# Graph attention with residual and layer norm: the score matmuls move from split float32r to plain float32, in two batches on column halves, with raw x kept on chip and attend placed between the two v halves

## What was changed

`yt` holds four chunks of y in plain float32 instead of two chunks in split form, and VectorE no longer makes a low part of y. The raw x^T of a group has a tile of its own, `xt_raw`, that all eight loads of the next group fill after the second score batch; x is split from there. A score matmul multiplies raw x by y in plain float32, 64 columns of one graph by the 64 of the same graph, and writes that graph's 64 partitions: eight matmuls per chunk again, in two batches of 32, after y chunk 4 and after the first half of v of tile 0. The softmax reads one compact tile. `v_split` has one slot per half, so attend of tile t-1 stands between the two halves of v of tile t, in every group. On ScalarE and VectorE the splits of the next x come after the split of the second half of v, and gather and residual come before it.

```diff
-        yt = place("yt", [P, 2, TILES, 2, P], f32r, c0 + 16 * KIB)
+        yt = place("yt", [P, 4, TILES * P], f32, c0 + 16 * KIB)
         rows_a = place("rows_a", [P, D], f32, c0 + 24 * KIB)
         rows_b = place("rows_b", [P, D], f32, c0 + 28 * KIB)
         xt_lo = place("xt_lo", [P, C, TILES * P], f32r, c0 + 32 * KIB)
 
 
-        v_split = place("v_split", [P, 2, 2, D], f32r, c0 + 48 * KIB)
-
-        landing = place("landing", [P, 2, 4, P], f32)
-        rows_c = place("rows_c", [P, D], f32)
-
-        attn = place("attn", [P, TILES, 2, 2, NODES], f32r)
+        v_split = place("v_split", [P, 2, 2, H], f32r, c0 + 48 * KIB)
+        rows_c = place("rows_c", [P, D], f32, c0 + 56 * KIB)
+
+        xt_raw = place("xt_raw", [P, TILES, 2, 4, P], f32)
+
+        attn = place("attn", [P, TILES, 2, 2, NODES], f32r, c0 + 60 * KIB)
+        g0 = top[0]
         gathered = place("gathered", [P, 2, D], f32)
+        wv_land = place("wv_land", [P, 2, H], f32, g0)
...
-        score_sum = psum[:, 2:4, :].rearrange("p b (t n) -> p (b t) n", t=2)
+        score_sum = psum[:, 2, :TILES * NODES].rearrange("p (t n) -> p t n", t=TILES)
...
+            def land_x(g):
+
+                wait(sp, scores_done, g * 2)
+                for t in range(TILES):
+                    for part in range(2):
+                        sp.dma_start(xt_raw[:, t, part, :, :], x_t[g, t, part]).then_inc(x_landed[t][part], 16)
...
             def group(g, before, more):
-                if more:
-                    land_x(g + 1, 0)
                 if before:
                     store_rows(g - 1, 2)
                     store_rows(g - 1, 3)
                 for t in (0, 1, 3):
                     load_rows(g, t)
                 if more:
-                    land_x(g + 1, 1)
-                    land_x(g + 1, 2)
+                    land_x(g + 1)
                 store_rows(g, 0)
                 load_rows(g, 2)
                 if more:
-                    land_x(g + 1, 3)
                     sp.wait_ge(edge_ready, g + 1)
                     sp.dma_start(adj_int[:, :, :], adj_t[g + 1]).then_inc(adj_loaded, 16)
...
-            def scores(g, oc):
-
-                if oc == 0:
+            def scores(g, half):
+
+                if half == 0:
                     wait(pe, scores_read, g * 1)
-                pe.wait_ge(y_lo_ready, g * 8 + (oc + 1))
-                for t in range(TILES):
-                    r = slice(t * P, t * P + P)
-                    y_both = yt[:, oc % 2, t, :, :].rearrange("p s n -> p (s n)")
-
-                    nc.tensor.matmul(score_sum[:, t, :], xt_hi[:, oc, r], y_both,
-                                     start=(oc == 0 and t % 2 == 0), stop=False, skip_group_check=True)
-                    last = nc.tensor.matmul(score_sum[:, t, :], xt_lo[:, oc, r], y_both,
-                                            start=False, stop=(oc == C - 1 and t % 2 == 1), skip_group_check=True)
+                for oc in range(4 * half, 4 * half + 4):
+                    pe.wait_ge(y_ready, g * 8 + (oc + 1))
+                    for t in range(TILES):
+                        for rows_b in GRAPHS:
+                            last = nc.tensor.matmul(score_sum[rows_b, t, :], xt_raw[:, t, half, oc % 4, rows_b],
+                                                    yt[:, oc % 4, t * P + rows_b.start:t * P + rows_b.stop],
+                                                    start=(oc == 0 and t == 0), stop=(oc == C - 1 and t == TILES - 1),
+                                                    skip_group_check=True)
                 last.then_inc(scores_done, 1)
 
...
-                                                v_split[:, t % 2, b, o], start=True, stop=True)
+                                                v_split[:, h, b, :], start=True, stop=True)
                     last.then_inc(attended_done, 1)
 
             def group(g, before, more):
@@ -347,21 +333,18 @@
                 y(g, 1)
                 if before:
                     attend(g - 1, TILES - 1)
+                for oc in range(2, 5):
+                    y(g, oc)
                 scores(g, 0)
-                for oc in range(2, C):
+                for oc in range(5, C):
                     y(g, oc)
-                    scores(g, oc - 1)
                 v(g, 0, 0)
-                scores(g, C - 1)
+                scores(g, 1)
                 v(g, 0, 1)
                 for t in range(1, TILES):
                     v(g, t, 0)
-                    if not more and t == TILES - 1:
-                        attend(g, t - 1)
-                        v(g, t, 1)
-                    else:
-                        v(g, t, 1)
-                        attend(g, t - 1)
+                    attend(g, t - 1)
+                    v(g, t, 1)
 
...
-                act.wait_ge(landed[part], land_count(g, t, part))
-                high(xt_hi[:, 4 * part:4 * part + 4, t * P:t * P + P], landing[:, part, :, :])\
-                    .then_inc(land_hi_split, 1)
+                act.wait_ge(x_landed[t][part], g * 16 + 16)
+                high(xt_hi[:, 4 * part:4 * part + 4, t * P:t * P + P], xt_raw[:, t, part, :, :])\
+                    .then_inc(x_hi_split, 1)
...
-                if h == 0:
-                    wait(act, attended_done, g * 8 + (2 * t - 2))
+                wait(act, attended_done, g * 8 + (2 * t - 1 + h))
                 for b, rows_b in enumerate(GRAPHS):
-                    high(v_split[rows_b, t % 2, b, h * H:(h + 1) * H], proj[h][rows_b, :]).then_inc(v_hi_ready, 1)
+                    high(v_split[rows_b, h, b, :], proj[h][rows_b, :]).then_inc(v_hi_ready, 1)
...
             def group(g, before, more):
                 for oc in range(C):
                     act.wait_ge(y_done, g * 8 + (oc + 1))
-                    wait(act, scores_done, g * 8 + (oc - 1))
-                    high(yt[:, oc % 2, :, 0, :], proj[oc % 2].rearrange("p (t n) -> p t n", t=TILES))\
-                        .then_inc(y_hi_ready, 1)
+                    if oc % 4 == 0:
+                        wait(act, scores_done, g * 2 + oc // 4)
+                    high(yt[:, oc % 4, :], proj[oc % 2]).then_inc(y_ready, 1)
                     if not before:
                         wv_high(2 * oc)
                         wv_high(2 * oc + 1)
@@ -430,19 +410,15 @@
                         gather(g - 1, TILES - 1)
                 for t in range(TILES):
                     v_high(g, t, 0)
-                    if more:
-                        act.wait_ge(xt_front_free, g * TILES + (t + 1))
-                        x_high(g + 1, t, 0)
-                        act.wait_ge(v_done, g * 8 + (2 * t + 2))
-                        x_high(g + 1, t, 1)
-                    if not more and t == TILES - 1:
+                    if t > 0:
                         gather(g, t - 1)
                     v_high(g, t, 1)
+                    if more:
+                        x_high(g + 1, t, 0)
+                        x_high(g + 1, t, 1)
                     if t == 0:
                         act.wait_ge(shifted, g + 1)
                         nc.scalar.activation(score[:, :, :], score[:, :, :], ACT.Exp).then_inc(exp_done, 1)
-                    elif more or t < TILES - 1:
-                        gather(g, t - 1)
 
...
-                dve.wait_ge(scores_done, g * 8 + 8)
-                for s in GRAPHS:
-                    last = nc.vector.tensor_copy(score[s, :, :], score_sum[s, :, P + s.start:P + s.stop])
-                last.then_inc(softmax_step, 1)
+                dve.wait_ge(scores_done, g * 2 + 2)
+                dve.wait_ge(edge_ready, g + 1)
+                nc.vector.scalar_tensor_tensor(score[:, :, :].rearrange("p t n -> p (t n)"),
+                                               score_sum[:, :, :].rearrange("p t n -> p (t n)"), 0.0,
+                                               edge[:, :, :].rearrange("p t n -> p (t n)"),
+                                               ALU.max, ALU.mult).then_inc(scores_read, 1)
+                dve.wait_ge(scores_read, g + 1)
+                nc.vector.reduce_max(peak[:, :], score[:, :, :], X).then_inc(softmax_step, 1)
                 step(g, 1)
...
-                    dve.wait_ge(y_hi_ready, g * 8 + (oc + 1))
-                    low(yt[:, oc % 2, :, 1, :], proj[oc % 2].rearrange("p (t n) -> p t n", t=TILES),
-                        yt[:, oc % 2, :, 0, :]).then_inc(y_lo_ready, 1)
...
                     v_low(g, t, 0)
                     if t == 0:
                         softmax_shift(g)
+                    if t > 0:
+                        residual(g, t - 1)
                     if t >= 2:
                         normalise(g, t - 2)
+                    v_low(g, t, 1)
+                    if t == 0:
+                        softmax_finish(g)
                     if more:
                         x_low(g + 1, t, 0)
                         x_low(g + 1, t, 1)
-                    early = not more and t == TILES - 1
-                    if early:
```

(82 more changed lines are left out.)

## The program it belongs to

```python
# x: (128, 64, 1024) f32, adj: (128, 64, 64) int32, weights: (1024, 1024) f32
output = einsum('bni,io->bno', x, weight)
q = einsum('bni,io->bno', x, wq)
k = einsum('bni,io->bno', x, wk)
alpha = einsum('bno,bmo->bnm', q, k)
alpha = maximum(alpha, 0.0) * (adj != 0)
alpha = softmax(alpha, axis=1)
out = layernorm(x + einsum('bnm,bmo->bno', alpha, output), axis=-1)
```

## Where the time went without the edit

| | |
|---|---|
| median of the runs | 1686.69 us |
| span of the profiled execution | 1685.7 us |
| TensorE matmul busy | 1667.2 us (99%) |
| VectorE busy / ScalarE busy | 836.6 us (50%) / 656.7 us (39%) |
| granted TensorE clock, 100 to 200, 850 to 950, 1500 to 1600 us | 1.00 |
| chain that ended last | PE 98%, DVE 1%, issue 1% |
| score matmuls (L309, L311), 128x256 | x512 each, 282 and 283 ns of one |
| large matmuls (L255 to L257), 128x512 | x2048 each, 389 to 390 ns of one |
| ScalarE copy to `v_split`, 64x512 | 593 ns, two per half of v |
| ScalarE copy to `xt_hi` / VectorE subtract to `xt_lo`, 128x512 | 631 ns / 689 ns |
| VectorE normalise of a tile, 128x1024 | 805 to 814 ns |
| VectorE subtract to `v_split`, 64x512 | 689 ns, two per half of v |

### Its profile

One profiled execution on the slowest core, in us unless ns is written; L12 is line 12 of the kernel. 1 busy time (PEld: TensorE's weight loads), 2 busy tenths in 40 slices (PEclk: granted clock), 3 DMA queues, 4 the chain that ended last, 5 costly groups with the idle time before them and its releaser, 6 DMA issues.

```text
span 1685.7 us, 21596 instructions
## 1 busy us (share of the span) xinstructions
PE 1667.2 (99%) x7808; PEld 1397.8 (83%) x7808; DVE 836.6 (50%) x1456; ACT 656.7 (39%) x1105; POOL 35.4 (2%) x69
## 2 busy tenths in 40 slices
PE   8999999999999999999999999999999999999997
PEld 7888888888888888888888888888888888888885
DVE  5224717355371735537173553717355371735536
ACT  5222615234161523516152351615335161533515
POOL 0000000000000000000000000000000000000000
PEclk9999999999999999999999999999999999999998
DMA  5112212113021210302121030212103021220301
GB/s 215 38 63 100 91 51 88 65 35 118 12 90 50 85 68 30 123 12 90 50 84 68 25 128 12 90 50 81 72 25 128 12 90 50 78 75 25 115 1 63
DMA packets 46102, 115.66 MB, mean 69 GB/s; under 512 B 5120, under 2 KB 7168, under 8 KB 46080
## 3 DMA queue, kind: packets, MB, share of 16 engines
q1 hardware_dynamic: 46080, 115.36, 19.5%
HBM read 81.79 MB, written 33.55 MB: 68 GB/s over the span
## 4 chain that ended last, share of the span: by engine, by line
PE 98%; DVE 1%; issue 1%; ACT 0%; DMA 0%; POOLq 0%; POOL 0%; SPq 0%; DVEq 0%
PE psum L255 29%; PE psum L256 29%; PE psum L257 29%; PE psum L311 4%; PE psum L309 4%; PE psum L341 3%; ACT gathered L416 0%; DMA raw_wk<-wk_t 0%; DVE rows_a L555 0%; DVE stats L558 0%; DVE v_split L454 0%; DVE rows_b L572 0%; DVE rows_c L572 0%; DVE wk_lo L454 0%; DVE rows_b L555 0%
## 5 line engine op out<-in xcount | busy, mean ns | idle before, releaser
L255 PE MATMUL psum<-xt_hi,m_hi 128*128 128x512 f32 x1024 | 399.6, 390 | 0.0
L256 PE MATMUL psum<-xt_lo,m_hi 128*128 128x512 f32 x1024 | 399.5, 390 | 0.0
L255 PE MATMUL psum<-wv_hi,xt_hi 128*128 128x512 f32 x1024 | 398.8, 389 | 0.0
L256 PE MATMUL psum<-wv_lo,xt_hi 128*128 128x512 f32 x1024 | 398.7, 389 | 0.0
L257 PE MATMUL psum<-xt_hi,m_lo 128*128 128x512 f32 x1024 | 398.3, 389 | 0.0
L257 PE MATMUL psum<-wv_hi,xt_lo 128*128 128x512 f32 x1024 | 398.3, 389 | 0.0
L454 DVE TENSOR_TENSOR yt<-psum,yt 128x512 fp32r<-128x512 f32 x128 | 88.5, 691 | 495.8 <-ACT yt L373 491.3
L416 ACT ACTIVATE gathered<-psum 64x512 f32<-64x512 f32 x512 | 303.4, 593 | 10.4 <-PE psum L341 1.5
L373 ACT ACTIVATE yt<-psum 128x512 fp32r<-128x512 f32 x128 | 76.5, 597 | 569.6 <-PE psum L257 569.2
L454 DVE TENSOR_TENSOR v_split<-psum,v_split 64x512 fp32r<-64x512 f32 x256 | 176.3, 689 | 104.1 <-ACT v_split L373 99.0
L257 PEld LDWEIGHTS psum<-xt_hi,m_lo 128*128 128x128 f32 x1024 | 192.3, 188 | 40.7
(11 more groups left out here) (47 smaller groups left out, 1030.6 us busy)
## 6 DMA issues: line engine op xcount, KB each, us to landing
landing<-x_t SPq DMA_DIRECT2D x128, 256.0 KB, 2.7
rows_a<-x SPq DMA_DIRECT2D x32, 512.0 KB, 3.6
out<-rows_a SPq DMA_DIRECT2D x32, 512.0 KB, 2.7
rows_b<-x SPq DMA_DIRECT2D x16, 512.0 KB, 4.7
rows_c<-x SPq DMA_DIRECT2D x16, 512.0 KB, 4.0
out<-rows_b SPq DMA_DIRECT2D x16, 512.0 KB, 2.8
out<-rows_c SPq DMA_DIRECT2D x16, 512.0 KB, 3.0
raw_wq<-wq_t SPq DMA_DIRECT2D x16, 256.0 KB, 8.2
```

Of the source, the lines that this page charges most:

```text
L255: nc.tensor.matmul(dst, left[0], right[0], start=first, stop=False)
L256: nc.tensor.matmul(dst, left[0], right[1], start=False, stop=False)
```

## Expected

TensorE was taken to bound the kernel, so its matmul time and every new wait count in full: 1687 + 80 (boundary) + 30 (attend) - 10 (score matmuls), about 1787 us, range 1732 to 1850.

## On the chip

Slower: a run takes 5.5% more time than it did.

The kernel after takes 1780.57 us (median of four runs, 1778.99 to 1780.83) against 1686.62 us before: 1.0554 times the time, 95% interval 1.0541 to 1.0567, or 94 us more.

The account below looks back on a forecast made before the run.

Parts of the forecast that it names:

- the chain behind the first half of v of tile 3: Group's boundary: next y waits for tile 3's split x, 11.7 us against TensorE's 6.4; about 5.3 us, 15 times, 80 us.
- attend of tile 0 waiting for the attention weights: Weights ready just before 854.9 us, now slightly later, v(1,0) ends at 853.3: 1.9 us, 16 times, 30 us.
- the price of a score matmul: The 1024 score matmuls in plain float32: taken as about 0.11 us each against 0.12 before, a saving of 10 us.
- both bounds: Score matmuls in four passes: about the same cost if column halves do not overlap; half, saving 61 us, if fully overlapped.
- The lowered clock: TensorE's clock after the new waits: would add to the forecast sum, no size given.
- the boundary wait: TensorE at the group's boundary, waiting for the next group's split x of tile 3: about 5.3 us, 15 times, 80 us.
- The strongest way to faster: Column halves overlap fully, saving 61 us; boundary wait only 2.6 us (40 us in all), attend waits for nothing: 1666 us.

## Afterwards

### Why the prediction was right, and where its terms were off

The change made the kernel 94 us slower, and the main cause is the order of work on ScalarE and VectorE at the end of a group: the split of tile 3's next x came behind gather, residual, normalise and the split of v. TensorE waited 80.4 us for it in 15 groups, and the y matmuls took 36 us more, 34 of them by running at half clock behind these waits. With the splits of the next x and of the second half of v of tile 3 put ahead of gather and residual, and everything else of the change kept, the kernel took 1662.2 us; with the order of tile 3 alone put into the kernel before, it took 1796.2 us against 1686.4.

- The prediction laid the chain behind the first half of v of tile 3 end to end (copy, gather and residual, normalise, two subtracts: 11.7 us against 6.4 us of TensorE work) and gave a wait of 5.3 us in 15 groups, 80 us. Measured: 5.2 to 5.6 us each, 80.4 us in all.
- It gave 1.9 us in 16 groups, 30 us, for attend of tile 0 waiting for the attention weights. Measured: 1.55 us in 15 groups, 23.2 us, and 0.8 us in the last, which has no next x to copy. It gave two reasons, and both held: attend now comes before the second half of v of tile 1, and two copies of x stand ahead of the exponential. With the exponential put ahead of the copies the wait fell to 0.87 us, 12.9 us in all, and the kernel from 1662.2 to 1651.3 us. The copies were therefore worth 0.7 us a group and not their full 1.15 us, as VectorE was still splitting the second half of v of tile 0; the rest comes with attend's place.
- The mis-sized term is the price of a score matmul, taken as 0.11 us and a saving of 10 us. It was 0.063 us, 57 us saved. The prediction had both bounds: the old price of 0.12 us if the two column halves do not overlap, half of it if they overlap fully; the step that failed is that it took a price next to the first. The trace shows the second. In one half alone a matmul costs 0.117 us; alternating, the halves start their records 7 ns apart and work side by side. With four matmuls in a row in one half, where the next block still starts before the last one is done, it was 0.082 us each, 83.9 us in all. With one matmul of 128 by 128 in place of two of 64 by 64 it was 0.218 us, 111.6 us in all, against 121.8 us before the change. So plain float32 and the skipped blocks bring some 10 us at most by themselves, and most of the 57 us is the overlap. A run with no overlap at all was not made; the 0.117 us is read from the stretches where one half works alone.
- The lowered clock was named as an addition and given no time. It cost 34 us. It came behind the boundary waits, with plain float32 matmuls (waits of 5.2 to 5.6 us) and without them (4.7 us); behind the 1.55 us waits of attend the clock stayed up, since the run that kept only those had its y matmuls back at 700.0 us and a mean clock of 0.997, as before.
- v and attend took 8 and 2 us more, which the prediction did not have. Some 5 of v's 8 us are the last matmul before each of 32 waits, which counts with its whole 0.39 us, and 3 are the edges of the 16 score batches that stand in v (0.32 us into a batch and 0.33 out of it, instead of 0.227); as much again stands in y. With the score matmuls at full width, 128 by 128, the step in is 0.23 us and the step out still 0.31. The Trainium skill, page "TensorEngine Tiling (Array Packing)", section "Key Properties", says that changing the tiling mode drains the engine; the step in agrees, but the step out is nearly as long where no tiling mode changes, and what it waits for stays open.

The forecast of 1787 us came within 7 us of 1780.6, but the saving too small by 47 us and the 36 us of slower y matmuls nearly cancelled: the direction and the boundary wait were understood, the size of the sum owed something to chance. The strongest way to faster was half there: the column halves did overlap and save nearly its 61 us, but the boundary wait was not 2.6 us.

### What to carry to other kernels

When TensorE is never idle, lay out the other engines' order at each buffer handover in microseconds, in the new order, before counting what the matmuls save: a split of 1.3 us put behind some 8 us of other work undid a 57 us gain. Give each such wait a second price, the slow matmuls behind it (here 34 us on 80), and look whether the work that frees or fills the next stage's input can go first. A small block-diagonal product is worth doing as blocks that alternate between the array's two column halves: one behind the other two such blocks cost about what one full-width matmul does (2 x 0.117 against 0.218 us), side by side 2 x 0.063 us.

### What the runs showed of the hardware that was not expected

- A plain float32 matmul of 64 weight columns by 64 columns costs 0.117 us where one column half works alone, 0.063 us with the edges of its batch when neighbours alternate between the halves, and 0.082 us when four in a row use the same half: the next block in the other half starts 0.29 us after the one before it and overlaps it. 128 by 128 costs 0.218 us. In all cases the trace has two records per matmul.
- At the boundary shown the granted clock fell to 0.50 about 4 us into the wait of 5.36 us, and matmuls of 512 columns then started 0.43 us apart. How many ran so differs from wait to wait, between 6 and 14 for waits that differ by 0.4 us at most. What decides it within one kernel was not tried.
